# A three-part layer stack on one core: loads in order of use, a reordered feed-forward layer, buffers of their own for the last units

### What is the reference?

```python
def gated_scan(x):            # block 1
    i, f, o = (sigmoid(x @ W + b) for W, b in ((Wi, bi), (Wf, bf), (Wo, bo)))
    s = tanh(x @ Ws + bs)
    h[t] = f[t] * h[t - 1] + i[t] * s[t]          # over the 4096 tokens
    return layernorm(x + o * h) * gamma + beta

def ffn(x):                   # blocks 2 and 4
    x_prev = x shifted by one token
    xr, xk = mu_r * x + (1 - mu_r) * x_prev, mu_k * x + (1 - mu_k) * x_prev
    return sigmoid(xr @ W_r.T) * (square(relu(xk @ W_k.T)) @ W_v.T)

def attention(x):             # block 3: causal, 16 heads of 16 channels
    return softmax(q @ k.T / 4, causal) @ v @ Wo.T + bo

x = x + gated_scan(layernorm(x))
x = x + ffn(layernorm(x))
x = x + attention(layernorm(x))
x = x + ffn(layernorm(x))
```

### Which lines change?

The weights and x go out on SyncE's queue in order of use, biases and other vectors on ScalarE's; block 2 of x comes before the weights of the later layers. "prepare" goes from VectorE to GpSimd. In the feed-forward layers "mix" is split and k comes before r. x has three buffers for two, the stream three for two. For the first two units, and for the last two in the last feed-forward layer, VectorE normalizes, subtracts and adds and ScalarE squares, in place of GpSimd. The last two units keep x in the stream buffers, with no store and reload; the very last has its own feed-forward buffers. The weights of the scheduler's choice and several of its costs have other values.

```diff
-X_ROWS = 2
+X_ROWS = 3
+STREAMS = 3
-MOST = {"max": 4, "scores": 5, "job": 5}
+MOST = {"max": 4, "scores": 5, "job": 4}
+EARLY = 2
+LATE = 2
+def at_ends(u, ln):
+    return u >= UNITS - LATE if ln == LAST else u < EARLY
-AHEAD = 209860
-LEAD = 1.0
-SOON, TWO = 0, -1400
+AHEAD = 2212205
+LEAD = 1.5
+SOON, TWO = 0, -1300
-WORTH = {"max": 2100, "dve": 1.0, "scores": 1750, "act": 1.25, "half": 0, "pv": -150, "stay": -4300, "two":
-         100, "ring": 150, "last": -1950, "job": 600, "age": 0.052, "same": 1200, "after": -1050, "rest": 0}
+WORTH = {"max": 2400, "dve": 1.0, "scores": 2650, "act": 1.562, "half": 450, "pv": 750, "stay": -4750, "two":
+         -650, "ring": 900, "last": -2850, "job": 900, "age": 0.021, "same": 750, "after": -900, "rest": 450}
...
+        if u < UNITS - LATE:
+            op(("store_x2", u), x2(u, FIRST))
...
+            op(("mixk", u, f), ("prepare",), ("subtract" if at_ends(u, f) else "diff", u, f), *so_on("mixr", u - 1, f))
+            op(("mixr", u, f), ("mixk", u, f))
+            op(("k", u, f, 0), ("mixk", u, f), *so_on("k", u - 1, f, 1))
+            op(("k", u, f, 1), ("k", u, f, 0))
+            op(("r", u, f, 0), ("mixr", u, f), *so_on("r", u - 1, f, 1))
...
+        F_BUFFERS = {False: (f_n, f_xT, f_xr, f_xk), True: (tok(3), columns(1 * ROW), chan(4), chan(8))}
+        def own(u, f):
+            return u == UNITS - 1 and f == LAST
+        def c_rows(u):
+            return a_stream[u % STREAMS] if u >= UNITS - LATE else c_stream
+        def c_columns(u):
+            return a_x1T if u == UNITS - 1 else c_aT
...
             sp.dma_start(a_x[0], rows(x, 0)).then_inc(x_loaded[0], 16)
-            for n, w, b in (("f", Wf, bf), ("i", Wi, bi), ("s", Ws, bs), ("o", Wo_gate, bo_gate)):
-                matrix(n, w, gates_loaded)
-                vector(n, b, gates_loaded)
-            for dst, v in ((gamma_b, gamma), (beta_b, beta)):
-                sp.dma_start(dst[:], v.partition_broadcast(P)).then_inc(gates_loaded, 16)
-            for n, w in (("r", WrT), ("k", WkfT), ("v", WvfT), ("aq", WqT), ("ak", WkT), ("av", WvT), ("ao", WoT)):
+            for n, w in (("f", Wf), ("i", Wi), ("s", Ws), ("o", Wo_gate)):
+                matrix(n, w, gate_loaded[n])
+            for u in range(1, X_ROWS):
+                sp.dma_start(a_x[u], rows(x, u)).then_inc(x_loaded[u], 16)
+            for n, w in (("v", WvfT), ("aq", WqT), ("ak", WkT), ("r", WrT), ("k", WkfT), ("av", WvT), ("ao", WoT)):
                 matrix(n, w, rest_loaded)
...
+                elif op[0] == "apply":
+                    _, u, ln = op
+                    dve.wait_ge(rstd_ready[ln], nth(u, ln) + 1)
...
+                    for j in range(UT):
+                        ins = nc.vector.tensor_scalar(dst[:, j], src[:, j], mean_var[:, ln, j, 0:1],
+                                                      rstd[:, ln, j:j + 1], ALU.subtract, ALU.mult)
...
+                elif op[0] == "square":
+                    _, u, f = op
+                    f_k = F_BUFFERS[own(u, f)][3]
+                    act.wait_ge(relu_ready, LAYER[u, f] + 1)
+                    act.activation(f_k, f_k, ACT.Square).then_inc(k2_ready, 1)
```

More of the change, by code:

```diff
@@ L96 @@
[L96 to L101, removed]
+            "v.copy": 500, "shift.copy": 480, "oT": 490, "square": 480, "act.load_k": 2800},
@@ L232, in offer @@
     def offer(k):
-        ready[engine[k[0]]][k] = max([seen[a] for a in after[k]], default=0.0)
+        ready[engine[k[0]]][k] = max([seen[a] for a in after[k]] + [LOADED.get(k[0], 0.0)])
     def done(k, t):
@@ L244, in schedule, with own @@
             offer(k)
-    ready["DVE"][("prepare",)] = 14000.0
+    def own(k):
+        return k[1:3] == (UNITS - 1, LAST)
     covered, work = [], 0
@@ L383, in schedule @@
                     continue
-                if k[0] == "ln.norm" and k[2] in (FIRST, LAST) and layer is not None:
+                if k[0] in ("ln.norm", "apply") and k[2] in (FIRST, LAST) and layer is not None and not own(k):
                     continue
@@ L417, in schedule @@
             else:
-                if name == "ln.norm" and k[2] in (FIRST, LAST):
+                if name in ("ln.norm", "apply") and k[2] in (FIRST, LAST) and not own(k):
                     layer = k[1:]
-                if name == "x2":
+                if name in ("x2", "accumulate") and not own(k):
                     layer = None
@@ L528, in build @@
         inv_sum = sb("inv_sum", [P, 2, TT, HG])
-        rows_ = sb("rows", [P, 19 * ROW + CT])
+        rows_ = sb("rows", [P, (17 + X_ROWS + STREAMS - 2) * ROW + CT])
         def tok(n):
@@ L587, in build @@
         mean_ready = [sem(f"mean_ready{n}") for n in range(5)]
+        rstd_ready = [sem(f"rstd_ready{n}") for n in range(5)]
         xn1_ready, x1_ready, n_ready, n3_ready = (sem(n) for n in ("xn1_ready", "x1_ready", "n_ready", "n3_ready"))
@@ L626, in build, with nth, load_keys @@
         for op in ORDER:
-            if op[0] == "ln.norm" and op[2] in (FIRST, LAST):
+            if op[0] in ("ln.norm", "apply") and op[2] in (FIRST, LAST):
                 LAYER[op[1:]] = len(LAYER)
+        def nth(u, ln):
+            return u - (UNITS - LATE if ln == LAST else 0)
+        def load_keys(queue, c):
+            queue.wait_ge(k_stored, 32 * (2 * c + 2))
+            for half in range(2):
+                for i, r in enumerate(K_PARTS):
+                    row = HALF * half + HD * i
+                    src = k_dram[r, :, c * CHUNK:(c + 1) * CHUNK].rearrange("(u h d) t -> h d u t", h=2, d=HD)
+                    queue.dma_start(k_stack[row:row + HD, :, c * CHUNK:(c + 1) * CHUNK],
+                                    src[half]).then_inc(k_loaded[c % 2], 16)
         def rows(dram, u):
@@ L653, in _ @@
                 sp.dma_start(dst, v.partition_broadcast(P)).then_inc(rest_loaded, 16)
-            sp.wait_ge(units_ready, 1)
-            for half in range(2):
-                row = HALF * half + SCORE_ROWS
-                sp.dma_start(
-                    k_stack[row:row + MAX_ROWS].rearrange("p u (c t) -> p (u c) t", t=CHUNK),
-                    unit_rows.rearrange("p (c t) -> p c t", c=1).to_broadcast(
-                        [MAX_ROWS, ALL_PAIRS * CHUNKS, CHUNK])).then_inc(unit_placed, 16)
@@ L662, in _ @@
             for op in ORDER:
-                if op[0] == "load_x" and op[1]:
+                if op[0] == "load_x" and op[1] >= X_ROWS:
                     u = op[1]
-                    if u >= X_ROWS:
-                        sp.wait_ge(x1_ready, u - X_ROWS + 1)
+                    if u == X_ROWS:
+                        sp.wait_ge(units_ready, 1)
+                        for half in range(2):
+                            row = HALF * half + SCORE_ROWS
+                            sp.dma_start(
+                                k_stack[row:row + MAX_ROWS].rearrange("p u (c t) -> p (u c) t", t=CHUNK),
+                                unit_rows.rearrange("p (c t) -> p c t", c=1).to_broadcast(
+                                    [MAX_ROWS, ALL_PAIRS * CHUNKS, CHUNK])).then_inc(unit_placed, 16)
+                    sp.wait_ge(x1_ready, u - X_ROWS + 1)
@@ L824, in _ @@
                     nc.gpsimd.tensor_scalar(a_f, a_f, 0.5, 0.5, ALU.mult, ALU.add).then_inc(f_affine, 1)
+                elif op[0] == "prev":
+                    _, u, f = op
+                    v = LAYER[u, f]
+                    if v and not own(u, f):
+                        pool.wait_ge(mixr_ready, v)
+                    if u:
+                        pool.wait_ge(last_ready, LAYER[u - 1, f] + 1)
+                    nc.gpsimd.tensor_copy(F_BUFFERS[own(u, f)][1][:, :, 0:1],
+                                          x_last[:, 0 if f == FIRST else 1]).then_inc(prev_ready, 1)
                 elif op[0] == "diff":
[L826 to L827 removed]
+                    _, u, f = op
+                    v = LAYER[u, f]
                     pool.wait_ge(xT_ready, v + 1)
+                    pool.wait_ge(prev_ready, v + 1)
                     if v:
[L830 to L834 removed]
+                        pool.wait_ge(full["kv"], v)
+                    nc.gpsimd.tensor_tensor(f_xr, f_xT[:, :, 0:UNIT], f_xT[:, :, 1:], ALU.subtract)\
+                        .then_inc(diff_ready, 1)
                 elif op[0] == "k2":
@@ L1050, in _ @@
                     ins.then_inc(mean_ready[ln], 1)
+                elif op[0] == "apply":
+                    _, u, ln = op
+                    dve.wait_ge(rstd_ready[ln], nth(u, ln) + 1)
+                    if ln == LN_X:
+                        if u >= STREAMS:
+                            dve.wait_ge(x2_stored[u % STREAMS], 16 * (u // STREAMS))
+                            dve.wait_ge(n3_ready, u - STREAMS + 1)
+                        dst, src, ready = a_stream[u % STREAMS], a_x[u % X_ROWS], xn1_ready
+                    elif ln == LN_A:
+                        if u:
+                            dve.wait_ge(full["x3T"], u)
```

(72 more changed lines are left out.)

408 lines of the change are left out of this document (223 added, 185 removed).

### Where does the old version spend its time?

How to read it: one execution, slowest core, us unless ns; L and a number is a source line. 1 busy time by engine, 2 the same in 40 slices (tenths; PEclk the granted TensorE clock), 3 DMA queues, 4 the chain that set the end, 5 groups by cost and what they waited for, 6 DMA issues and landing times.

```text
span 1904.9 us, 34309 instructions
## 1 busy us (share of the span) xinstructions
PE 1763.9 (93%) x12684; PEld 766.1 (40%) x12684; DVE 1569.8 (82%) x3150; ACT 1311.1 (69%) x2721; POOL 486.0 (26%) x796
## 2 busy tenths in 40 slices
PE   4489999999999999999999999999999999999983
PEld 3366555454454353533435334333332233332222
DVE  3247687989889999899899999999999999999301
ACT  1124465666666767678686885888888888888970
POOL 3544633424423222222122322210110000110002
PEclk8698999999999999999999999999999999999997
DMA  3031202000210200200001000011000000000000
GB/s 91 23 66 30 57 24 48 21 24 29 42 33 18 43 18 22 38 17 17 23 11 34 21 13 26 6 27 12 17 6 12 6 6 1 12 13 1 1 1 17
DMA packets 58042, 44.03 MB, mean 23 GB/s; under 512 B 8852, under 2 KB 57876, under 8 KB 57876
## 3 DMA queue, kind: packets, MB, share of 16 engines
q1 hardware_dynamic: 57876, 41.85, 9.2%
HBM read 24.52 MB, written 16.78 MB: 22 GB/s over the span
## 4 chain that ended last, share of the span: by engine, by line
PE 27%; DVE 22%; ACT 5%; issue 2%; POOL 1%; SPq 0%; DMA 0%; POOLq 0%; DVEq 0%; ACTq 0%
DVE span_max L1118 20%; PE psum L1366 9%; PE psum L1345 5%; ACT probs L948 5%; PE psum L1313 4%; PE psum L1181 4%; PE psum L1175 3%; PE psum L1169 1%; DVE rows L1087 1%; PE psum L1375 0%; POOL rows L777 0%; DVE rows L1095 0%; SPq L709 0%; PE psum L1320 0%; DMA q_stack<-shift_rows 0%
## 5 line engine op out<-in xcount | busy, mean ns | idle before, releaser
L1118 DVE TENSOR_REDUCE span_max<-psum 128x1 f32<-128x512 f32 (+3 forms) x2304 | 1312.0, 637 | 75.3 <-PE psum L1313 48.1
L948 ACT ACTIVATE probs<-psum 128x512 f32<-128x512 f32 (+3 forms) x2304 | 1117.7, 589 | 226.0 <-PE psum L1345 223.4
L1313 PE MATMUL psum<-k_stack,q_stack 48*128 48x512 f16 (+3 forms) x2304 | 562.1, 366 | 22.2 <-DVE span_max L1118 13.5
L1366 PE MATMUL psum<-probs,v_aug 128*17 128x512 f32 (+3 forms) x4608 | 568.2, 565 | 2.7 <-ACT oT L955 1.4
L1345 PE MATMUL psum<-q_stack,k_stack 50*128 50x512 f16 (+3 forms) x2304 | 535.6, 366 | 10.8 <-DMA q_stack<-shift_rows 4.3
L1345 PEld LDWEIGHTS psum<-q_stack,k_stack 50*128 50x128 f16 x2304 | 149.3, 93 | 495.6 <-ACT probs L948 413.7
L1313 PEld LDWEIGHTS psum<-k_stack,q_stack 48*128 48x128 f16 x2304 | 166.9, 94 | 218.3 <-DVE span_max L1118 133.7
L856 POOL TENSOR_SCALAR_AFFINE_SELECT probs<-probs 128x512 f32<-128x512 f32 x128 | 82.3, 646 | 501.6 <-ACT probs L948 501.1
L1366 PEld LDWEIGHTS psum<-probs,v_aug 128*17 128x17 f32 x4608 | 76.8, 95 | 139.5 <-issue 122.8
L838 POOL TENSOR_TENSOR rows<-rows 128x512 f32<-128x512 f32 x32 | 33.8, 1056 | 328.1 <-ACT rows L902 328.1
L885 ACT ACTIVATE rows<-psum,cols 128x256 f32<-128x256 f32 x128 | 53.4, 473 | 91.2 <-PE psum L1175 72.5
(11 more groups left out here) (113 smaller groups left out, 1329.9 us busy)
## 6 DMA issues: line engine op xcount, KB each, us to landing
k_stack<-k_parts SPq DMA_DIRECT2D x48, 128.0 KB, 4.7
q_stack<-q_parts SPq DMA_DIRECT2D x192, 32.0 KB, 1.9
rows<-in_x SPq DMA_DIRECT2D x16, 256.0 KB, 2.7
x_rows<-rows SPq DMA_DIRECT2D x16, 256.0 KB, 2.2
rows<-x_rows SPq DMA_DIRECT2D x16, 256.0 KB, 2.7
q_parts<-rows SPq DMA_DIRECT2D x32, 128.0 KB, 2.0
k_parts<-rows SPq DMA_DIRECT2D x32, 128.0 KB, 2.0
out<-rows SPq DMA_DIRECT2D x16, 256.0 KB, 2.2
```

Of the source, the lines that this page charges most:

```text
L948: act.activation(probs[:, tile % PROBS, i, q0:], bank(b)[:, q0:], ACT.Exp, scale=SCALE / QK_SCALE).then_inc(exp_done, 1)
L1118: nc.vector.tensor_reduce(span_max[:, s % SPAN_RING, row:row + 1, k0 // SPAN:k0 // SPAN + 1], bank(b)[:, 0:k1 - k0], AX.X, ALU.max).then_i ...
L1313: ins = nc.tensor.matmul(bank(b)[:, 0:k1 - k0], q_stack[row:row + SCORE_ROWS, s % Q_RING, u, qt * P:(qt + 1) * P], k_stack[row:row + SCORE ...
L1366: ins = nc.tensor.matmul(pv_bank[32 * h:32 * h + VW, q0:], v_aug[:, j, g * HG + h, :], probs[:, tile % PROBS, h, q0:], start=(j == 0), sto ...
```

### How long did it take before?

| | |
|---|---|
| time, median of 3 (range) | 1905.45 us (1899.78 to 1905.84) |
| the profiled execution: time, span | 1907.31 us, 1904.9 us |
| PE (TensorE) busy | 1763.9 us, 93% |
| DVE (VectorE) busy | 1569.8 us, 82% |
| ACT (ScalarE) busy | 1311.1 us, 69% |
| POOL (GpSimd) busy | 486.0 us, 26% |
| mean granted TensorE clock | 0.968 |

### What was expected?

TensorE was taken to set the pace in the middle, busy 779 of 800 us, with time to win at the two ends. 1905.4 - 20 (head) - 27 (tail) - 3 (middle) gave about 1856 us, range 1840 to 1876 us.

### What happened to the run time?

Run time went down by 2.4%.

| | before | after |
|---|---|---|
| time, median (range) | 1905.64 us (1899.78 to 1908.35, 4 runs) | 1857.41 us (1857.08 to 1860.82, 4 runs) |
| ratio after / before, 95% interval | | 0.9755 [0.973, 0.978] |
| profiled execution: time, span | 1907.31 us, 1904.9 us | 1857.59 us, 1855.9 us |
| TensorE busy, mean granted clock | 1763.9 us, 0.968 | 1749.0 us, 0.985 |

The account below looks back on a forecast made before the run.

Parts of the forecast that it names:

- 20 us at the start: Head: earlier first tanh plus faster first unit's chain, 23 us in all, of which 20 count since later units come one by one.
- 27 us at the end: Tail: last two units run together, 24 us less; one chain shortened by 3 to 6 us; counted as 27 us.
- 3 us in the middle: Middle of the kernel: TensorE sets the pace, no matmul is removed, work is only reordered by other weights; 3 us gained.
- k ahead of r: Head, first unit's feed-forward chain: one or two us gained; in the tail, k no longer waits behind r's 3.69 us.
- The first tanh: Head: ScalarE's first tanh, at 31 us, starts some 13 us earlier with x's load moved up and biases on the other queue.
- The first unit's transpose: Head: first unit's chain to its feed-forward transpose, lasting till 62.4 us, gains from the earlier start, VectorE and k's order.
- VectorE in GpSimd's place: Head, first unit's chain: TensorE idles 12.6 us behind GpSimd; VectorE instead should win some 8 us more.
- The new weights: Middle: other scheduler weights only reorder TensorE's work; 3 us gained.
- The way to the other side: Middle: new matmul order adds 3.5% idle time over 1650 us, 58 us, ending near 1915 us; slower given chance 0.04.

### Why the prediction came out near the measured time, and which step of it was missing

Forecast were 1856 us from 20 us at the start, 27 us at the end and 3 us in the middle. (The sum as written gives 1855.4 us.) Measured were 1857.4 us, and between the two traces 19.1, 25.4 and 4.5 us. Here the start runs until VectorE writes the first row of attention results, the middle from there until it writes the last, and the end is the rest. The net terms hold, but the reasoning left out one cost and sized two of the three gains too low. With the cost removed, the gains in the traces are 29.2, 26.5 and 31.3 us. The two misses nearly cancel, so the closeness of the total is in part luck.

**The main cause.** The gain of 48 us is the balance of parts worth about 86 us and one hidden cost of 38 us. With GpSimd's normalizing put back to an addition of the negated mean, all else and the whole list of work kept, the kernel took 1819.8 us, 85.8 us below the kernel before. The part that can be told by itself is the end, where the last two units run together: with one set of buffers, the store and reload and GpSimd put back there, the time went from 1857.4 to 1882.1 us, 24.7 us. The other parts are meant to bring units to TensorE sooner and keep it fed; each was taken out of the 1819.8 us kernel alone: the third buffers for x and the stream (46.9 us), the scheduler's new weights (20.1 us), VectorE and ScalarE for the first two units (19.5 us), k ahead of r (10.6 us). In each of these runs the scheduler also made its list anew. Together with the end these make 122 us, more than the 86 us there are, so they depend on each other; the third buffers alone in the kernel before gave only some 10 us. How the 86 us divide among them is therefore not a well-posed question beyond the end's 25 us, and I leave it so.

**The step that was missing: GpSimd's subtraction.** The change normalizes with subtract-and-multiply where the kernel before used add-and-multiply on a negated mean. The full diff has it, the prediction does not name it, and its sum holds nothing for it. The instruction on 128x256 takes 1253 ns instead of 578 ns; back as an addition it takes 581 ns, and the kernel is 37.6 us faster. The Trainium skill, "GPSIMD Engine Reference", section "3.1 Elementwise — side-by-side cycle accounting", gives about 1.8 cycles per element at 1.2 GHz at best, for a tight loop. An estimate by it for 256 elements is 384 ns. With all fixed cost the additions here are 197 ns above it, the subtractions 869 ns.

**Start: 20 us forecast, 19.1 us measured; right as a net, with two sizes off.** The first tanh was to come some 13 us earlier and came 15.6 us earlier. The reasons given were the load moved up and the biases on the other queue. With blocks 1 and 2 of x queued behind the weights again, block 1 still landed at 19.4 us instead of 29.9, which leaves 10.5 of the 18.3 us to the second queue and what else the new start does; the time rose by 5.0 us in the median, by 1 us in two runs and by 9 us in the other two. The first unit's transpose was to win 21 us and won 14.9 us (62.4 to 47.5 us); GpSimd's preparing of the weights, and VectorE's wait for the matmuls behind it, held this unit's normalizing back until 35.8 us, a move of work that the prediction did not weigh. The subtraction cost a further 10.1 us at the first attention row. VectorE in GpSimd's place was put at 8 us; with GpSimd back for the first two units (and the addition) the first attention row came 9.9 us later, and the whole took 19.5 us more. k ahead of r was put at one or two us; with r ahead again (and the addition, and the list made anew) that row came 12.1 us later.

**Middle: 3 us forecast, 4.5 us measured; right only as a balance.** TensorE was 97% busy there, and the prediction took that as little left to win. With the addition the middle is 1627.4 us, 31.3 us less than before, and the subtraction gives 26.8 us of it back. The new weights, priced at 3 us, are worth 14.5 us with the subtraction and 20.1 us with the addition. The change alone left TensorE 52.6 us idle in the middle, where it was 43.2 us before; with the addition it is 30.1 us. What the 97% also hid is that a busy TensorE need not be at full clock: the span times (1 - mean granted clock), an upper bound of what the low clock can cost, was 61.0 us before, 27.8 us after and 14.5 us with the addition. Much of that lies at the two ends, where the clock was 0.80 in the first 100 us before and 0.93 after.

**End: 27 us forecast, 25.4 us measured.** Right in mechanism and size: the last two units run together, and the 4.9 us of store and reload are gone. The span ends 6.9 us behind the first of them instead of 29.8 us (6 instead of 30 was the forecast), and the first is 2.5 us faster (3 to 6 was the forecast). With the old end put back the stretch from the last attention row on was 56.8 us instead of 31.6 us.

**The way to the other side**, an order of matmuls that costs TensorE more than the ends give back, did not come about at that size: TensorE's idle time in the middle rose by 9.4 us, not 58, and with the addition it is 13.1 us below the kernel before. So that rise goes with the subtraction, and the new weights are a gain.

### What carries over to other kernels?

Price every instruction form that a change introduces, also where it computes the same: one ALU operation swapped on GpSimd cost 38 us of 86. When an engine at 26% of its time gets slower, look at where its work comes in a row ahead of the bottleneck (three normalizings in 10.3 us), not at its share. And on a kernel that keeps TensorE 97% busy, read the granted clock beside the busy time: short waits that look cheap can be followed by a stretch at 1.2 GHz. With two buffers in place of three, in the kernel with the addition, TensorE's busy time for the same matmuls rose by 35.8 us, and the span times (1 - clock) by 35.9 us. That the third buffers pay by avoiding such stretches is not shown: alone in the kernel before they gave some 10 us with the clock at 0.968 as before.

### What did the hardware show that was not expected?

- GpSimd's TENSOR_SCALAR on 128x256 float32 with two per-partition scalars: 578 and 581 ns for add then multiply, 1253 ns for subtract then multiply. On VectorE a pair of the subtracting ones took 0.73 us in the changed kernel's timeline (17.98 us); no run has the adding form there, so whether the two forms differ on VectorE is not shown.
- TensorE fell to the 1.2 GHz level behind some microseconds of single matmuls with gaps of 0.2 to 0.4 us, and then stayed there through at least a 10 us window in which it was 98% busy. Executions of one and the same kernel (blocks 1 and 2 of x late) came out at 1858.3 and 1858.5 us with a clock of 0.984, and at 1866.4 and 1867.0 us with 0.981.
